# DLRM tower: the product ring goes from 6 buffers to 5, the ring of transposed embeddings from 22 to 24

## The chip, the cores and the metric

The kernel runs on one core of one Trainium2 chip. The metric is the device time of one execution, in microseconds; lower is better. A core has a matrix engine (TensorE, PE in the rows; its weight loads are listed apart as PEld), VectorE (DVE), ScalarE (ACT), GpSimd (POOL), and SyncE (SP), which only starts transfers here. Each engine runs its own instructions in order, and engines wait for each other through counting semaphores.

## The reference

There are 2048 samples and 32 tables; each sample takes one row of 64 numbers from every table. For each of the 496 pairs of tables there is a 64x64 matrix, and the pair's score is row times matrix times row. The scores and 16 dense numbers go through a small network.

```python
e = jnp.stack([tbl_0[ids[:, 0]], ..., tbl_31[ids[:, 31]]], axis=1)        # 2048 x 32 x 64
row_idx, col_idx = np.triu_indices(32, k=1)
z = jnp.einsum('bpe,fpe,bpf->bp', e[:, row_idx, :], kernel, e[:, col_idx, :])   # 2048 x 496
h = jnp.concatenate([z, dense_ctx], axis=1)
h = jnp.maximum(h @ W_top1 + b_top1, 0.0)
h = jnp.maximum(h @ W_top2 + b_top2, 0.0)
y = h @ W_top3
```

Everything is float32.

## The kernel before

The samples go in 4 **chunks** of 512. The tables go in 16 pairs of tables, q = 0 to 15. GpSimd gathers the rows of a pair with 8 indirect DMAs; TensorE turns them (`turn(c, q)`, four 128x128 transposes into `side_ps`), and ScalarE copies the result into a slot of `xt` (`store`, L456 to L461). `xt` has `XT_RING` = 22 slots, taken in turn by c * 16 + q; `store` waits, for c * 16 + q >= 22, until VectorE has done all units of the chunk whose slot is overwritten (L458, L459).

The scores of a chunk are made in 124 **units**. For a unit TensorE writes two banks of PSUM (`bilinear`, L395 and L396, or L399 to L403 for a "special" unit, L407 and L409 for a "batch" unit), and VectorE multiplies these 1024 columns by the other row of the pair (L577). PSUM holds three such outputs (`y_ps`, `Y_RING` = 3), so the unit g waits for VectorE's product of unit g - 3 (L389).

- 96 of the units are **duos** ("block" or "special"). Their product goes into `products`, a ring of `PRODUCT_RING` = 6 buffers of 128x2x512. Two duos make a **quad**, which `add_up` (L414 to L424) sums over the partitions by four products with a selector, on TensorE into `sum_ps`. The last of these raises `quad_summed`. Before the product of duo d VectorE waits until `(d - PRODUCT_RING) // 2 + 1` quads are summed (L569), for duo d overwrites the product of duo d - PRODUCT_RING.
- 28 of the units are **batch** units. Their product goes into a ring of its own (`batch_products`), and ScalarE sums it with 16 instructions (`sum_batch`, L529). They have no part in `quad_summed`.

The order on TensorE is written out by tables. `UNIT` is the order of the units. `SUMS_AFTER` says after which unit which quads are summed: from unit 23 of the first chunk on it is always two quads at once, after the duo with number 4k+1, or, where a batch unit follows this duo, after that batch unit. The two quads are 2k-2 and 2k-1, so they hold the duos 4k-4 to 4k-1. The stretch from one such pair of sums to the next is called a **cycle** below, S is the time at which its first sum starts, and u1 is the first unit behind the sums. In each chunk the sums stand behind the units 1, 5, 11, 17, 23, 29, 34, 39, 45, 50, 56, 61, 66, 72, 77, 83, 88, 93, 99, 104, 109, 113, 117 and 121 (the first chunk has single sums at other places before its unit 23). Behind units 11 to 104 the unit right before the sums is a batch unit; behind the others it is a duo.

`SIDE_AT` puts the **side jobs** (the turns, and the network of the chunk before) next to the sums: at most one between the last unit and the sums, and one between the sums and u1. In chunks 1 to 3 a job stands between sums and u1 behind the units 1, 11, 23, 29, 34, 39, 45, 61, 72, 83 and 104, and in all chunks but the last also 113, 117 and 121; in the first chunk behind 23, 29, 34, 45, 61, 72, 83, 104, 113, 117 and 121. Behind the other sums u1 follows at once.

The order of one cycle is thus: sums of two quads, a side job or none, then 4 duos with one batch unit behind them (u1, u2, u3, u4, B5), or 4 duos with two (u1, u2, B3, u4, u5, B6), or 4 duos alone. The duo 4k+1 is always the last duo of the cycle: u4, or u5 where B3 stands among them.

Of the kernel before, what the change touches and what calls it, by code (L numbers as in the profile page):

```python
# [16 lines left out]
PAIRS = F // 2  # L17
KEPT = 4
ROW_RING = 3
XT_RING = 22  # L20
Y_RING = 3
PRODUCT_RING = 6
BATCH_RING = 3
Z_RING = 4
SPECIALS = PAIRS // 4
# [142 lines left out]
def dlrm_tower(nc, ids, tables, pair_kernel, dense, w1, b1, w2, b2, w3, out):  # L168
    with ExitStack() as ctx:
# [6 lines left out]
        def sb(name, shape, dt=F32):  # L176
            return ctx.enter_context(nc.sbuf_tensor(name, shape, dt))

        kernel_sb = sb("kernel_sb", [P, len(STORED), 2 * E])
        xt = sb("xt", [P, XT_RING, N])  # L180
        special = sb("special", [P, 2, N])
        kept_rows = sb("kept_rows", [P, 2, TILES, 2 * KEPT, E])
        rows = sb("rows", [P, ROW_RING, TILES, 2, E])
        products = sb("products", [P, PRODUCT_RING, 2, N])
        batch_products = sb("batch_products", [P, BATCH_RING, 2, 2 * KEPT, E])
# [45 lines left out]
        def x_of(c, q):  # L231
            return xt[:, (c * PAIRS + q) % XT_RING]

# [66 lines left out]
        def _(pe):  # L300
# [113 lines left out]
            def add_up(c, quad):  # L414
# [5 lines left out]
                for m in range(4):  # L420
                    last = nc.tensor.matmul(sum_ps[32 * m:32 * m + 32, :], selector[:, 30 - 2 * s:62 - 2 * s],  # L421
                                            products[:, (2 * g + m // 2) % PRODUCT_RING, m % 2, :],
                                            start=(s == 0), stop=(s == Z_QUADS - 1))
# [28 lines left out]
        def _(act):  # L452
# [3 lines left out]
            def store(c, q):  # L456
                k = SIDE["turn", c, q]
                if c * PAIRS + q >= XT_RING:  # L458
                    act.wait_ge(unit_multiplied, ((c * PAIRS + q - XT_RING) // PAIRS + 1) * UNITS)  # L459
                act.wait_ge(side_ready, k + 1)  # L460
# [89 lines left out]
        def _(dve):  # L550
# [5 lines left out]
            for g in range(CHUNKS * UNITS):  # L556
# [10 lines left out]
                else:  # L567
                    if duos >= PRODUCT_RING:
                        dve.wait_ge(quad_summed, (duos - PRODUCT_RING) // 2 + 1)  # L569
                    if kind == "block":  # L570
                        by = x_of(c, s).unsqueeze(1).to_broadcast([P, 2, N])
                    else:
                        dve.wait_ge(special_kept, 4 * (c * SPECIALS + s + 1))
                        by = special[:]
                    into = products[:, duos % PRODUCT_RING]
                    duos += 1
# [46 lines left out]
```

## Time and profile before

| | us |
|---|---|
| median of 3 runs (lowest to highest) | 855.78 (855.71 to 855.85) |
| the profiled execution | 855.71 |
| its span, first to last instruction | 853.9 |
| TensorE busy | 792.5 (93%) |
| VectorE busy | 571.5 (67%) |
| ScalarE busy | 536.9 (63%) |
| GpSimd busy | 484.0 (57%) |

The busy time of TensorE is modelled: neighbouring matmuls overlap in the rows, so it says how long the engine had work in hand, not how hard it worked. The rows below are from the same profiled execution. Times at the start of a row of a timeline are microseconds from the start of the span.

### The profile page before, as it was taken

To read this page: it belongs to the slowest core of one execution; us is meant where nothing else is said; L and a number is where in the kernel's file an instruction comes from. 1 tells how busy PE (TensorE), PEld (TensorE's weight loads), DVE (VectorE), ACT (ScalarE), POOL (GpSimd) and SP (SyncE) were. 2 spreads that over 40 slices of the span, in tenths; PEclk is the share of its full clock that TensorE was granted. 3 is DMA by queue.
4 is the path that set the end of the run, shared out by engine and by line. 5 is a ranking of instruction groups with operands and counts; after the bars stand their busy time and mean duration, and the time that the engine had idled before them with its cause. 6 is when DMAs were issued, how large, how long until landed. Compare 5 with 4: busy or idle time off the path is not lost.

```text
span 853.9 us, 13664 instructions
## 1 busy us (share of the span) xinstructions
PE 792.5 (93%) x4064; PEld 280.0 (33%) x4064; DVE 571.5 (67%) x499; ACT 536.9 (63%) x3757; POOL 484.0 (57%) x518
## 2 busy tenths in 40 slices
PE   0448889999999999999999999999999999999998
PEld 0113323333333333333333333333343333333333
DVE  0126677888757756888766656788867565788860
ACT  0016959877428847887526858687734867777802
POOL 6777777777676553477766573377766574120000
PEclk9968999999999999999999999999999999999999
DMA  9511111111111010011111110011111111000000
GB/s 339 179 26 27 27 28 27 27 28 29 25 25 25 21 21 13 16 27 28 27 24 25 21 28 13 10 27 28 27 24 26 20 27 19 4 10 1 2 1 0
DMA packets 21890, 27.82 MB, mean 33 GB/s; under 512 B 11060, under 2 KB 11316, under 8 KB 21688
## 3 DMA queue, kind: packets, MB, share of 16 engines
q0 software_dynamic: 16384, 16.81, 10.0%
q1 hardware_dynamic: 5432, 10.14, 3.3%
q8 instruction: 32, 0.52, 0.2%
q14 instruction: 42, 0.34, 0.1%
HBM read 26.91 MB, written 0.01 MB: 32 GB/s over the span
## 4 chain that ended last, share of the span: by engine, by line
PE 84%; POOL 10%; issue 3%; ACT 2%; DMA 1%; DVEq 0%; DVE 0%
PE y_ps L395 36%; PE sum_ps L421 19%; PE y_ps L407 12%; POOL rows L273 6%; PE side_ps L330 5%; POOL kept_rows L273 4%; PE side_ps L311 3%; PE side_ps L337 3%; ACT batch_products L529 2%; PE y_ps L399 2%; PE y_ps L354 1%; PE y_ps L363 1%; PE side_ps L344 1%; PE y_ps L396 1%; PE y_ps L358 0%
## 5 line engine op out<-in xcount | busy, mean ns | idle before, releaser
L577 DVE TENSOR_TENSOR products<-y_ps,xt 128x1024 f32<-128x1024 f32 x368 | 430.1, 1218 | 240.8 <-PE y_ps L396 240.8
L273 POOL DMA_INDIRECT rows<-tbl_dram,idx x384 | 362.3, 944 | 228.2 <-PE side_ps L311 116.7
L529 ACT ACTIVATE batch_products<-batch_products 128x64 f32<-128x64 f32 x1792 | 428.7, 243 | 40.8 <-DVE batch_products L577 40.4
L395 PE MATMUL y_ps<-xt,kernel_sb 64*128 64x512 f32 x736 | 363.4, 620 | 10.7 <-ACT xt L454 10.7
L396 PE MATMUL y_ps<-xt,kernel_sb 64*128 64x512 f32 x736 | 363.4, 620 | 0.0
L529 ACT ACTIVATION_READ_ACCUMULATOR batch_products<-batch_products 128x1 f32 x1792 | 338.7, 189 | 0.0
L395 PEld LDWEIGHTS y_ps<-xt,kernel_sb 64*128 64x128 f32 x736 | 127.9, 189 | 200.7 <-issue 101.5
L421 PE MATMUL sum_ps<-products,selector 128*32 128x512 f32 x1536 | 190.3, 600 | 1.3 <-DVE products L577 1.3
L273 POOL DMA_INDIRECT kept_rows<-tbl_dram,idx x128 | 121.0, 945 | 40.2 <-issue 38.1
L577 DVE TENSOR_TENSOR batch_products<-y_ps,kept_rows 128x1024 f32<-128x1024 f32 x112 | 136.1, 1215 | 0.5 <-PE y_ps L409 0.5
L396 PEld LDWEIGHTS y_ps<-xt,kernel_sb 64*128 64x128 f32 x736 | 127.5, 189 | 0.0
L454 ACT ACTIVATE xt<-side_ps 128x512 f32<-128x512 f32 x64 | 37.7, 589 | 138.5 <-PE side_ps L311 130.5
L407 PE MATMUL y_ps<-kernel_sb,xt 64*128 64x512 f32 x224 | 121.4, 622 | 0.1
L409 PE MATMUL y_ps<-kernel_sb,xt 64*128 64x512 f32 x224 | 121.5, 623 | 0.0
L421 PEld LDWEIGHTS sum_ps<-products,selector 128*32 128x32 f32 x1536 | 40.7, 109 | 125.6 <-issue 107.8
L407 PEld LDWEIGHTS y_ps<-kernel_sb,xt 64*128 64x128 f32 x224 | 37.3, 187 | 72.3 <-DVE batch_products L577 28.3
L311 PE MATMUL side_ps<-identity,rows 128*128 128x128 f32 x192 | 32.0, 290 | 14.9 <-DMA rows<-tbl_dram,idx 14.9
L311 PE MATMUL side_ps<-identity,kept_rows 128*128 128x128 f32 x64 | 12.3, 323 | 32.2 <-DMA kept_rows<-tbl_dram,idx 32.2
L454 ACT ACTIVATE special<-xt 64x512 f32<-64x512 f32 x64 | 40.2, 628 | 2.6
L311 PEld LDWEIGHTS side_ps<-identity,rows 128*128 128x128 f32 x192 | 20.4, 142 | 54.5 <-issue 35.0
L409 PEld LDWEIGHTS y_ps<-kernel_sb,xt 64*128 64x128 f32 x224 | 37.3, 187 | 0.0
L330 PE MATMUL side_ps<-z_sb,w_sb 128*128 128x512 f32 x72 | 34.1, 610 | 0.0
(45 smaller groups left out, 243.7 us busy)
## 6 DMA issues: line engine op xcount, KB each, us to landing
kernel_sb<-pair_kernel_dram SPq DMA_DIRECT2D x15, 512.0 KB, 11.1
rows<-tbl_dram,idx POOLq DMA_INDIRECT x384, 2.4
kept_rows<-tbl_dram,idx POOLq DMA_INDIRECT x128, 2.4
w_sb<-w_dram SPq DMA_DIRECT2D x1, 1024.0 KB, 18.2
w_sb<-w_dram SPq DMA_DIRECT2D x1, 512.0 KB, 17.9
kernel_sb<-pair_kernel_dram SPq DMA_DIRECT2D x1, 256.0 KB, 3.0
idx<-ids_dram SPq DMA_DIRECT2D x1, 192.0 KB, 6.6
z_batch<-dense_dram SPq DMA_DIRECT2D x4, 32.0 KB, 2.0
```

The costliest lines, as they stand in the source:

```text
L273: pool.indirect_dma_start(rows_of(c, q, t)[:, h, :], None, tables[j], bass.IndirectOffsetOnAxis(ap=idx[:, c, t, j:j + 1], axis=0)).then_in ...
L311: last = nc.tensor.transpose(side_ps[:, t * P:(t + 1) * P], rows_of(c, q, t).rearrange("p h e -> p (h e)"), identity[:])
L330: last = nc.tensor.matmul(tower_bank(c, 1, n), w1_sb[:, kb, n * P:n * P + P], z_of(c, kb), start=(kb == 0), stop=(kb == 3))
L337: last = nc.tensor.matmul(tower_bank(c, 2, n), w2_sb[:, kb, n * P:n * P + P], h1_sb[:, kb, :], start=(kb == 0), stop=(kb == 3))
L395: nc.tensor.matmul(y[:, 0, :], kernel_sb[low, d, :], x_of(c, q)[low, :], start=True, stop=True)
L396: last = nc.tensor.matmul(y[:, 1, :], kernel_sb[high, d, :], x_of(c, q)[high, :], start=True, stop=True)
L407: nc.tensor.matmul(y[:, 0, :], x_of(c, s)[low, samples], kernel_sb[low, d:d + KEPT, :].rearrange("p d f -> p (d f)"), start=True, stop=True)
L409: last = nc.tensor.matmul(y[:, 1, :], x_of(c, s)[high, samples], kernel_sb[high, d:d + KEPT, :].rearrange("p d f -> p (d f)"), start=True, ...
L421: last = nc.tensor.matmul(sum_ps[32 * m:32 * m + 32, :], selector[:, 30 - 2 * s:62 - 2 * s], products[:, (2 * g + m // 2) % PRODUCT_RING, ...
L454: return nc.scalar.activation(dst, src, ACT.Copy)
L529: last = nc.scalar.activation(product, product, ACT.Copy, accum_out=z_batch[:, t, column:column + 1])
L577: nc.vector.tensor_tensor(into, y[:], by, ALU.mult).then_inc(unit_multiplied, 1)
```

## The change

Two constants change places in memory. `xt` gets two more slots of 2 KB per partition, and `products` loses one buffer of 4 KB per partition; the buffers between the two move up by 4 KB, and all later ones keep their addresses. The order of the instructions on every engine stays the same. What the constants enter is the slot numbers and two waits: that of `store` on `unit_multiplied`, L459, and that of VectorE on `quad_summed`, L569.

```diff
-XT_RING = 22
+XT_RING = 24
 Y_RING = 3
-PRODUCT_RING = 6
+PRODUCT_RING = 5
```

The lines in which they stand, unchanged:

```python
                if c * PAIRS + q >= XT_RING:
                    act.wait_ge(unit_multiplied, ((c * PAIRS + q - XT_RING) // PAIRS + 1) * UNITS)
...
                    if duos >= PRODUCT_RING:
                        dve.wait_ge(quad_summed, (duos - PRODUCT_RING) // 2 + 1)
```

## Rows read from the trace of the kernel before

**Rows 1.** The page: busy us (share) xinstructions of each engine, and the granted clock.
```profile
PE 792.5 (93%) x4064; PEld 280.0 (33%) x4064; DVE 571.5 (67%) x499; ACT 536.9 (63%) x3757; POOL 484.0 (57%) x518
...
PEclk9968999999999999999999999999999999999999
```

**Rows 2.** Waits: engine, line, waited for: us in total, times, longest us.
```profile
DVE products L577 <- PE y_ps L396: 240.8, 104, 30.3
...
PEld y_ps L395 <- DVE products L577: 72.9, 127, 0.8
...
PEld y_ps L407 <- DVE batch_products L577: 28.3, 34, 0.9
```

**Rows 3.** Timeline of PE, sums to sums: start us, us, engine, line, operation.
```profile
157.31 1.92 PE L421 MATMUL sum_ps<-products,selector 128*32 128x512 f32 x16
159.16 0.69 PE L395 MATMUL y_ps<-xt,kernel_sb 64*128 64x512 f32 x1
...
162.75 0.69 PE L395 MATMUL y_ps<-xt,kernel_sb 64*128 64x512 f32 x1
...
163.88 0.69 PE L407 MATMUL y_ps<-kernel_sb,xt 64*128 64x512 f32 x1
...
164.94 1.50 PE L421 MATMUL sum_ps<-products,selector 128*32 128x512 f32 x12
```

**Rows 4.** Timeline of DVE in that cycle.
```profile
160.34 2.35 DVE L577 TENSOR_TENSOR products<-y_ps,xt 128x1024 f32<-128x1024 f32 x2 [0.96 <-PE y_ps L396]
162.61 1.21 DVE L577 TENSOR_TENSOR batch_products<-y_ps,kept_rows 128x1024 f32<-128x1024 f32 x1
163.74 2.35 DVE L577 TENSOR_TENSOR products<-y_ps,xt 128x1024 f32<-128x1024 f32 x2
```

**Rows 5.** Timeline of PE, second chunk, a turn between sums and u1, then without.
```profile
376.55 1.93 PE L421 MATMUL sum_ps<-products,selector 128*32 128x512 f32 x16
378.41 0.66 PE L311 MATMUL side_ps<-identity,rows 128*128 128x128 f32 x4
...
383.64 1.92 PE L421 MATMUL sum_ps<-products,selector 128*32 128x512 f32 x16
385.49 0.69 PE L395 MATMUL y_ps<-xt,kernel_sb 64*128 64x512 f32 x1
...
386.03 0.59 PE L395 MATMUL y_ps<-xt,kernel_sb 64*128 64x512 f32 x1
...
387.31 0.59 PE L395 MATMUL y_ps<-xt,kernel_sb 64*128 64x512 f32 x1
...
388.17 0.59 PE L395 MATMUL y_ps<-xt,kernel_sb 64*128 64x512 f32 x1
...
389.08 0.69 PE L407 MATMUL y_ps<-kernel_sb,xt 64*128 64x512 f32 x1
...
390.14 1.92 PE L421 MATMUL sum_ps<-products,selector 128*32 128x512 f32 x16
```

**Rows 6.** Timeline of DVE in these two cycles.
```profile
380.17 4.62 DVE L577 TENSOR_TENSOR products<-y_ps,xt 128x1024 f32<-128x1024 f32 x4 [1.34 <-PE y_ps L396]
384.71 1.22 DVE L577 TENSOR_TENSOR batch_products<-y_ps,kept_rows 128x1024 f32<-128x1024 f32 x1
386.67 4.62 DVE L577 TENSOR_TENSOR products<-y_ps,xt 128x1024 f32<-128x1024 f32 x4 [0.75 <-PE y_ps L396]
```

**Rows 7.** Timeline of PE, first chunk: the sum of one quad alone.
```profile
53.39 1.06 PE L421 MATMUL sum_ps<-products,selector 128*32 128x512 f32 x8
```

**Rows 8.** Timeline of DVE around the sums at 214.47, with a duo before them.
```profile
214.40 2.34 DVE L577 TENSOR_TENSOR products<-y_ps,xt 128x1024 f32<-128x1024 f32 x2
217.50 4.62 DVE L577 TENSOR_TENSOR products<-y_ps,xt 128x1024 f32<-128x1024 f32 x4 [0.75 <-PE y_ps L396]
```

**Rows 9.** Timeline of PE, second chunk, around unit 50: a job before the sums.
```profile
327.44 3.70 PE L337 MATMUL side_ps<-h_sb,w_sb 128*128 128x512 f32 x8
331.08 1.92 PE L421 MATMUL sum_ps<-products,selector 128*32 128x512 f32 x16
```

**Rows 10.** Timeline of DVE at the same place.
```profile
327.85 1.22 DVE L577 TENSOR_TENSOR batch_products<-y_ps,kept_rows 128x1024 f32<-128x1024 f32 x1
334.11 2.36 DVE L577 TENSOR_TENSOR products<-y_ps,xt 128x1024 f32<-128x1024 f32 x2 [5.05 <-PE y_ps L396]
```

**Rows 11.** Waits of ACT for PE and DVE, in total over the span.
```profile
ACT xt L454 <- PE side_ps L311: 130.5, 34, 16.6
ACT batch_products L529 <- DVE batch_products L577: 40.4, 26, 5.1
...
ACT xt L454 <- DVE products L577: 8.0, 2, 4.0
```

**Rows 12.** Timeline of ACT: one of the two waits in the last row above.
```profile
424.04 0.60 ACT L454 ACTIVATE xt<-side_ps 128x512 f32<-128x512 f32 x1 [3.98 <-DVE products L577]
```

**Rows 13.** Waits of PE for ACT, 120 to 850 us.
```profile
PE y_ps L395 <- ACT xt L454: 6.6, 4, 1.6
```

## The prediction

> **What bounds the kernel now.** The page comes first: TensorE has work in hand for 93% of the span at a granted clock of nine tenths or more in all slices but two near the start, the others stay at 67% or less [rows 1]. So the end is set by TensorE's program, and by whatever holds it up. The waits show what holds it: the weight loads of the units wait for VectorE's products 127 and 34 times in these two groups alone, at most 0.9 us each, while VectorE waits 104 times for TensorE, 240.8 us in all [rows 2]. Neither engine is the bound alone. In the timelines of a cycle the reader sees how they take turns. All times from here on count from S, the start of a cycle's sums.
>
> A cycle with one batch unit and nothing between sums and u1 [rows 5, 6]: S is 383.64. TensorE starts u1 at S + 1.85. Its second pass starts at 386.03 and lasts 0.59, to 386.62, and VectorE starts at 386.67: it follows TensorE by 0.05. So VectorE has u1 at S + 3.03, after 0.75 of waiting. From there it goes back to back. Four products and the start of the fifth are 384.71 - 380.17 = 4.54 apart, a step of 1.135 each, though one alone lasts 1.22. Its u2 ends at 386.67 + 1.135 + 1.22 = 389.02, and TensorE starts B5, which needs u2's place in PSUM, at 389.08: TensorE follows VectorE by 0.06. The next sums start 1.06 behind B5, at 390.14. The cycle is 6.50. So from S + 3.03 on VectorE is the bound and TensorE its follower: a product u1 that comes later moves the next sums by the same amount.
>
> A cycle with two batch units is the same [rows 3, 4]: VectorE has u1 at 160.34, again S + 3.03, and B3 at 162.61, which ends at 163.83; TensorE starts B6 at 163.88 and the sums at 164.94. The cycle is 7.63.
>
> With a turn between sums and u1, VectorE has u1 at 380.17, S + 3.62 [rows 5, 6], and its wait is longer, 1.34.
>
> **The change, part by part.**
>
> **The longer ring of embeddings: nothing.** The wait of `store` differs where c * 16 + q - 22 and c * 16 + q - 24 fall in different chunks, or where one is below zero. These are turns 6 and 7 of chunks 1, 2 and 3, six waits. Before, they ask for all units of the chunk before; they stand behind unit 11 of their own chunk, and TensorE could not start unit 3 of that chunk without the last product of the one before. So all six are met long before, and taking them away gives nothing. ScalarE's waits agree: for `xt` it waits for the transposes, 130.5 us, and for VectorE twice, 8.0 us in all [rows 11]. One of these two is at 424.04, with the turns of chunk 2 that stand at the end of chunk 1 [rows 12]. That is a turn 1, not a 6 or 7: there only chunk 0 is asked for, and the row's releaser is inferred from a neighbour that ended then.
>
> **The shorter ring of products: a new wait.** Duo d waited for (d - 6) // 2 + 1 quads, and now waits for (d - 5) // 2 + 1. For even d that is the same number. For odd d it is one more. d = 4k+3 now needs quad 2k-1, which TensorE has summed before it even starts the duo 4k+2, so that is met. d = 4k+1 now needs quad 2k-2, and this is the first of the two sums that stand behind it on TensorE, behind the batch unit too. So the last duo of every cycle, which VectorE took when its columns were ready, now waits until the first sum ends. What is queued behind it on VectorE is the batch unit, and then u1. There is no deadlock in it: the first sum holds duos 4k-4 and 4k-3, which VectorE has done.
>
> When does that gate open? One sum of a quad alone takes 1.06 [rows 7], and VectorE follows TensorE by 0.05, so at S + 1.11. Before, with a batch unit at the end, VectorE took the last duo earlier: in the first of the two cycles the fourth product starts at 380.17 + 3 x 1.135 = 383.58, S - 0.06, and the batch unit at 384.71, S + 1.07 [rows 6]. The gate delays this duo by 1.17. It then runs to the batch unit at S + 2.245 and is free for u1 at S + 1.11 + 2 x 1.135 = S + 3.38. What that costs depends on when u1's columns come:
>
> - batch unit last, nothing before u1: they come at S + 3.03. u1 is 0.35 late, 1.17 less the 0.82 that VectorE stood idle. TensorE feels it as soon as VectorE is the bound: u4 can start at 3.38 + 1.22 + 0.06 = 4.66, before it was 388.17, S + 4.53; B5 at 3.38 + 1.135 + 1.22 + 0.06 = 5.79, before S + 5.44 [rows 5]; the sums at 6.85. With two batch units B6 needs B3: 3.38 + 2 x 1.135 + 1.22 + 0.06 = 6.93, sums at 7.99. Both are 0.35 longer. The places in PSUM in between are free in time: u2 needs the gated duo, 1.11 + 1.22 + 0.06 = 2.39, and starts a unit ahead of u3; u3 needs the batch unit, 2.245 + 1.28 = 3.53, and starts at 387.31, S + 3.67 [rows 5].
> - batch unit last, a turn before u1: S + 3.62 against 3.38. It is hidden with 0.24 to spare. A job of layer 2 there hides more.
> - a duo last: at 214.47 VectorE starts the second of two products at 215.5, S + 1.07, and u1 at 217.50, S + 3.03 [rows 8]. The gated duo starts at 1.11 and is done by 2.33. Nothing.
> - a job before the sums does not help: the gate counts from S. Behind unit 50 of the second chunk the job runs from 327.44, the sums start at 331.08 and VectorE has u1 at 334.11, S + 3.03 [rows 9, 10]. It stood idle for 5.05 and the last duo had been done long before; now that duo waits through the job, and u1 is 0.35 late here too.
>
> How many cycles pay? By the order of the program those with a batch unit last and nothing before u1: behind units 50, 56, 66, 77, 88, 93 and 99 of all four chunks, behind 39 of the first and behind 17 of the other three: 28 + 1 + 3 = 32. In the first chunk before unit 23 single sums come earlier, so there the quads asked for are done. No cycle hands its delay on twice, for VectorE stands idle before each gate. So 32 x 0.35 = **11.2 us**.
>
> **ScalarE** gets the gated batch product up to 1.17 later. It waits for such products 40.4 us already [rows 11], and needs what it sums only three batch units on. It makes TensorE wait four times, 6.6 us, for an `xt` [rows 13], at turn 11; there it comes from the copy of the bank of sums, which counts from S as before. I take nothing, and keep 4 us as the bound above: a wait of that kind once more per chunk, at most 1 us of it.
>
> The bounds of the gate: VectorE might start with the end of the sum or a little ahead of its modelled end, 1.00 to 1.06 in place of 1.11, which gives 0.24 to 0.30 a cycle, 8 to 10 us; or, as far as its 1.22 goes, later, see the third rival.
>
> The sum against the profiled execution: its span is 853.9, and 855.71 - 853.9 = 1.8 lies around it. 853.9 + 11.2 = 865.1, the execution 866.9. The median of the runs is 0.07 above the profiled one, so **867.0 us**.
>
> **The rivals.**
>
> 1. **The gate opens early enough, and nothing is slower.** If VectorE may start by S + 0.76, then 0.76 + 2 x 1.135 = 3.03 and the idle time before u1 swallows the whole. For it: 0.75 to 0.96 of idle time stands there in every such cycle [rows 4, 6]. Against it: the sum of one quad takes 1.06, and its semaphore comes with its last matmul. The price is 0, 855.8 us. Chance 0.06, in which stands also that the wait is met for a reason that I don't see.
> 2. **The gate opens late.** If the first sum's end is seen only with that of the second, 1.92 after S [rows 5], u1 can start at 1.97 + 2.27 = 4.24. The 32 cycles pay 1.21 each, 38.7, and those with a turn before u1 pay 0.62: 27 in chunks 1 to 3 and 5 in the first behind unit 39, 32 x 0.62 = 19.8. Together 58.5, so 914 us. Against it: the two quads raise the semaphore one by one. The point from which turn cycles join in is S + 1.35. Chance 0.05.
> 3. **VectorE does not overlap behind the gate.** The two products then take 1.22 each instead of 1.135: 1.11 + 2.44 = 3.55, 0.52 a cycle, 16.6 us, 872.4 us. Every back-to-back pair in the timelines overlaps [rows 4, 6], also where each had its own wait to meet. Chance 0.03. The Trainium skill, page "VectorE: DVE Perf Modes", section "The DRAIN you can't avoid", says that the next operation does not start until the pipe is empty; read as an end-to-start rule it would give this rival's time, while the rows have the next start 0.085 before the end.
> 4. **ScalarE turns late** and TensorE waits for `xt` in more places: up to 870 to 877. Chance 0.04.
> 5. **Fewer waits help.** The six waits of `store` would have to be worth over 11 us; ScalarE's whole waiting for VectorE at `xt` is 8.0 [rows 11]. Chance 0.01.
>
> **How the numbers follow.** The forecast, 864 to 870, has 0.81; the rivals 0.06, 0.05, 0.03, 0.04 and 0.01. The range goes from 863.5, a gate at S + 1.00, to 872.5, which takes in the third rival and half of the fourth: about 0.85 stands in it. A measurement here can tell about 0.2%, 1.7 us, from no change. Slower by more than that: 0.93. Within it: 0.06. Faster: 0.01.
>
> **What would show it.** VectorE's last duo of a cycle starts 1.11 behind the start of the sums, with a wait named on TensorE's line 421, which the waits of before don't have. u1 stands at S + 3.38 in the 32 cycles and at S + 3.62 behind a turn. The cycle of 6.50 becomes 6.85, and that of 7.63 becomes 7.98; the cycles with a turn and those with a duo last keep their length. VectorE's busy time is unchanged. The turns 6 and 7 stand as before against their neighbours. The prediction is wrong if cycles with a turn grow, if the 32 don't, or if ScalarE makes TensorE wait more than four times behind the first chunk's start.

## The result and the profile after

| | before | after |
|---|---|---|
| median | 855.77 us (855.71 to 855.85, 4 runs) | 871.23 us (869.72 to 871.24, 4 runs) |
| the profiled execution | 855.71 | 872.61 |
| its span | 853.9 | 870.8 |

The ratio is 1.0176, 95% interval 1.0158 to 1.0194: slower by 15.5 us where 11.2 were forecast. Executions of either kernel lie on steps about 1.5 us apart: of the 38 runs of the kernel before, 4 of them in the table and 34 brought along by the experiments, 20 are at 855.6 to 856.0, 14 at 857.0 to 857.3 and 4 at 858.5 to 858.8; the changed kernel has 869.72, 871.2 three times, and 872.61 in the profiled one. Lowest against lowest is 14.0 us.

The page after, busy time and granted clock:

```profile
span 870.8 us, 13663 instructions
...
PE 806.7 (93%) x4064; PEld 274.5 (32%) x4064; DVE 576.7 (66%) x499; ACT 537.4 (62%) x3757; POOL 484.0 (56%) x518
...
PEclk9979989999999999999999999999999999999999
```

VectorE does the same products, of 1219 ns each against 1218. That it is busy for 576.7 us against 571.5 [rows 1] comes from overlap that is lost: 332 products start before the one ahead of them has ended, where 387 did. The waits after (engine, line, waited for: us in total, times, longest us):

```profile
DVE products L577 <- PE sum_ps L421: 157.1, 83, 6.6
...
DVE products L577 <- PE y_ps L396: 100.8, 35, 30.4
...
PEld y_ps L395 <- DVE products L577: 87.2, 173, 0.8
ACT batch_products L529 <- DVE batch_products L577: 63.0, 32, 6.2
...
PEld y_ps L407 <- DVE batch_products L577: 43.4, 66, 0.9
...
PE y_ps L395 <- ACT xt L454: 10.8, 10, 1.7
```

The first row did not exist before [rows 2]: 83 times VectorE waits for a sum. TensorE's weight loads wait for VectorE 173 and 66 times in the two groups that had 127 and 34. The timeline shows why. TensorE, sums to sums, the same place as [rows 5]:

```profile
392.28 1.92 PE L421 MATMUL sum_ps<-products,selector 128*32 128x512 f32 x16
394.14 0.69 PE L395 MATMUL y_ps<-xt,kernel_sb 64*128 64x512 f32 x1
...
397.03 0.69 PE L395 MATMUL y_ps<-xt,kernel_sb 64*128 64x512 f32 x1
...
398.16 0.69 PE L407 MATMUL y_ps<-kernel_sb,xt 64*128 64x512 f32 x1
...
399.22 1.07 PE L421 MATMUL sum_ps<-products,selector 128*32 128x512 f32 x8
```

And VectorE there:

```profile
393.49 1.23 DVE L577 TENSOR_TENSOR products<-y_ps,xt 128x1024 f32<-128x1024 f32 x1 [1.19 <-PE sum_ps L421]
394.63 1.22 DVE L577 TENSOR_TENSOR batch_products<-y_ps,kept_rows 128x1024 f32<-128x1024 f32 x1
395.76 3.48 DVE L577 TENSOR_TENSOR products<-y_ps,xt 128x1024 f32<-128x1024 f32 x3
```

The last duo of the cycle starts at S + 1.21, after 1.19 of waiting for the sum; the batch unit at S + 2.35; u1 at S + 3.48, where it was S + 3.03. B5 follows at S + 5.88 (5.44 before), and the cycle is 399.22 - 392.28 = 6.94 where it was 6.50. One cycle earlier a turn stands ahead of u1. TensorE, then VectorE:

```profile
385.20 1.92 PE L421 MATMUL sum_ps<-products,selector 128*32 128x512 f32 x16
387.05 0.66 PE L311 MATMUL side_ps<-identity,rows 128*128 128x128 f32 x4
```
```profile
386.40 1.23 DVE L577 TENSOR_TENSOR products<-y_ps,xt 128x1024 f32<-128x1024 f32 x1 [1.19 <-PE sum_ps L421]
387.54 1.22 DVE L577 TENSOR_TENSOR batch_products<-y_ps,kept_rows 128x1024 f32<-128x1024 f32 x1
388.81 3.49 DVE L577 TENSOR_TENSOR products<-y_ps,xt 128x1024 f32<-128x1024 f32 x3
```

The gate is at S + 1.20 here too, but u1 is at S + 3.61, as before, and the cycle is 392.28 - 385.20 = 7.08, as 383.64 - 376.55 = 7.09 was [rows 5]. Over the whole span the starts of the sums, set against those of before, shift by 0.42 to 0.45 behind each of the 32 places that the prediction lists and, from unit 39 of the first chunk on, by at most 0.01 anywhere else. In the first chunk these are 8 steps, 3.49 us in all; in the others 24 steps, 10.44 us.

That is 13.93 of the 16.9 us between the spans. The other 2.96 are there already at unit 39 of the first chunk, whose sums start at 122.36 where they started at 119.40; 2.84 of them arise between the sums of unit 34 and those of unit 39. The stretches around it, after and then before (stretch: us, busy us of PE, PEld, DVE, ACT and POOL with their counts, granted clock, DMA share, GB/s):

```profile
109.00:113.50 4.50, 2.48 (x20) 0.42 (x16) 2.93 (x3) 0.43 (x4) 3.34 (x4) 1.00 0.12 26
113.50:120.50 7.00, 6.26 (x16) 2.92 (x18) 2.45 (x2) 4.41 (x33) 5.16 (x6) 0.51 0.14 27
120.50:125.00 4.50, 4.50 (x30) 1.38 (x28) 2.66 (x3) 0.00 (x0) 3.59 (x4) 1.00 0.16 29
```
```profile
113.50:120.50 7.00, 6.33 (x36) 2.60 (x40) 4.57 (x5) 4.41 (x33) 5.17 (x7) 1.00 0.13 27
```

In 7 us TensorE did 16 matmuls instead of 36: its granted clock was at its lower level of 1.2 GHz (0.51 in the row), right after it had stood for 2.76 us waiting for gathered rows. In the profiled execution of before the wait is there too, 2.81 us, and the clock stays at 2.4 GHz (1.00).

### The profile page after: what moved, and what is told of

It is laid out like the page before. It is cut to its first block, busy times and chain, and to the rows that moved or that the text cites. A ratio compares the mean times of both kernels' runs of the same rounds, so it can differ in the third digit from the quotient of the medians.

```text
span 870.8 us, 13663 instructions
## 1 busy us (share of the span) xinstructions
PE 806.7 (93%) x4064; PEld 274.5 (32%) x4064; DVE 576.7 (66%) x499; ACT 537.4 (62%) x3757; POOL 484.0 (56%) x518
## 4 chain that ended last, share of the span: by engine, by line
PE 84%; POOL 9%; issue 3%; ACT 2%; DMA 1%; DVEq 0%; DVE 0%
PE y_ps L395 36%; PE sum_ps L421 19%; PE y_ps L407 12%; POOL rows L273 6%; PE side_ps L330 5%; POOL kept_rows L273 3%; PE side_ps L311 3%; PE side_ps L337 3%; ACT batch_products L529 2%; PE y_ps L399 2%; PE y_ps L354 1%; PE y_ps L363 1%; PE side_ps L344 1%; PE y_ps L396 1%; PE y_ps L358 0%
## 5 line engine op out<-in xcount | busy, mean ns | idle before, releaser
L577 DVE TENSOR_TENSOR products<-y_ps,xt 128x1024 f32<-128x1024 f32 x368 | 437.0, 1219 | 260.0 <-PE sum_ps L421 157.1
L395 PE MATMUL y_ps<-xt,kernel_sb 64*128 64x512 f32 x736 | 371.7, 626 | 11.3 <-ACT xt L454 10.8
L396 PE MATMUL y_ps<-xt,kernel_sb 64*128 64x512 f32 x736 | 371.7, 626 | 0.0
L395 PEld LDWEIGHTS y_ps<-xt,kernel_sb 64*128 64x128 f32 x736 | 124.7, 189 | 217.1 <-issue 97.1
L396 PEld LDWEIGHTS y_ps<-xt,kernel_sb 64*128 64x128 f32 x736 | 124.2, 189 | 0.0
L407 PEld LDWEIGHTS y_ps<-kernel_sb,xt 64*128 64x128 f32 x224 | 35.7, 186 | 76.1 <-DVE batch_products L577 43.4
L409 PEld LDWEIGHTS y_ps<-kernel_sb,xt 64*128 64x128 f32 x224 | 35.7, 186 | 0.0
```

The lines of the kernel that those rows point to most:

```text
L395: nc.tensor.matmul(y[:, 0, :], kernel_sb[low, d, :], x_of(c, q)[low, :], start=True, stop=True)
L396: last = nc.tensor.matmul(y[:, 1, :], kernel_sb[high, d, :], x_of(c, q)[high, :], start=True, stop=True)
L407: nc.tensor.matmul(y[:, 0, :], x_of(c, s)[low, samples], kernel_sb[low, d:d + KEPT, :].rearrange("p d f -> p (d f)"), start=True, stop=True)
L409: last = nc.tensor.matmul(y[:, 1, :], x_of(c, s)[high, samples], kernel_sb[high, d:d + KEPT, :].rearrange("p d f -> p (d f)"), start=True, ...
L577: nc.vector.tensor_tensor(into, y[:], by, ALU.mult).then_inc(unit_multiplied, 1)
```

## The experiments

**The product ring alone.**

```diff
-PRODUCT_RING = 6
+PRODUCT_RING = 5
```

> PRODUCT_RING 5 with XT_RING left at 22: the product half of the change alone. My theory (the gate on the last duo of each cycle is the whole cost, the embedding ring gives nothing): the same as the changed kernel, 869.7 to 872.6 us, with the 32 cycles longer by 0.43 to 0.44. Rival (the two longer slots give or cost something by themselves, through the six waits or through the shifted addresses): more than 2 us away from the changed kernel.

Measured: 871.16 us (869.74 to 871.22), ratio 1.0162 (1.0140 to 1.0184). The same steps as the changed kernel, to 0.02 us at the lowest. The two slots more of `xt` show no effect. The other half alone, 24 slots with 6 product buffers, was not tried.

**The wait alone.**

```diff
-                    if duos >= PRODUCT_RING:
-                        dve.wait_ge(quad_summed, (duos - PRODUCT_RING) // 2 + 1)
+                    if duos >= 5:
+                        dve.wait_ge(quad_summed, (duos - 5) // 2 + 1)
```

> Both rings as before (6 and 22), so all addresses as before, but VectorE waits for quad_summed as if the ring had 5 buffers. My theory (the wait alone costs it): 869.7 to 872.6 us. Rival (where the buffers lie, or which slot a product goes to, matters): 855.8 us, or somewhere between.

Measured: 871.21 us (871.19 to 872.74), ratio 1.0174 (1.0152 to 1.0196). With every buffer where it was, the wait costs the whole. Addresses and slots show no part in it.

**The wait in the first chunk alone**, `slack = 5 if c == 0 else 6` in place of the 5:

> Rings as before; the stricter wait in the first chunk alone, 8 of the 32 cycles that pay. By the gate alone: 855.8 + 8 x 0.435 = 859.3 us. My theory is that the changed kernel's excess over 855.8 + 32 x 0.435 = 869.7 us comes from the first 120 us, where TensorE waits for gathers and its granted clock falls after such a wait: so this kernel should show 859.3 in some runs and 1.4 to 3 us more in others, up to 862.3. Rival (the excess comes from later): 859.3 in every run, within 0.2.

Measured: 860.78 us median; 859.12 once, 860.75 to 860.95 four times. **The wait in the other chunks alone**, `slack = 6 if c == 0 else 5`:

> Rings as before; the stricter wait in chunks 1 to 3 alone, 24 of the 32 cycles. Theory: 855.8 + 24 x 0.435 = 866.2 us in every run, within 0.2, and no lower clock anywhere that the kernel before doesn't have, since the first chunk is left as it was. Rival (the excess comes from later than the first chunk): 866.2 in some runs and 1.4 to 3 us more in others.

Measured: 867.70 us median; 866.31 once, 867.69 to 867.76 three times. The lowest of each is where the count of cycles puts it: 859.3 and 866.2 were expected. The costs add up per cycle. The theory of the excess was right on the place, but the change is not needed for it. The profiled executions of both runs lie one step up, and both have it at unit 39 of the first chunk, whose sums start at 121.11 and 120.98 where they started at 119.40. The same stretch as above, for the first and then for the second of the two:

```profile
113.50:120.50 7.00, 6.17 (x22) 2.88 (x24) 3.25 (x3) 4.41 (x33) 5.17 (x7) 0.76 0.14 26
```
```profile
113.50:120.50 7.00, 6.29 (x24) 2.88 (x24) 3.41 (x3) 4.41 (x33) 5.17 (x7) 0.76 0.14 27
```

The mean granted clock is 0.76 there, so one step is about half of the stretch at the lower level, and the two steps of the changed kernel's profiled execution are the whole of it. The profiled executions of the two experiments above have 0.76 there too, with sums 1.5 us late at unit 39. But it comes without the late gate of the first chunk too: with that chunk as before, three of four runs still have 1.4 us more, and the runs of the kernel before that came with these two show it too, 857.3 twice and 858.8 once.

**The two waits of VectorE in the other order.** The gate opened at 1.20 where the forecast had 1.11.

```diff
@@ block.vector, on the changed kernel @@
-                dve.wait_ge(unit_ready, g + 1)
...
+                dve.wait_ge(unit_ready, g + 1)
                 nc.vector.tensor_tensor(into, y[:], by, ALU.mult).then_inc(unit_multiplied, 1)
```

> The changed kernel with VectorE's two waits in the other order: first for the sum (quad_summed), then for the columns (unit_ready). In the changed kernel the last duo of a cycle starts 1.20 behind the start of the sums, 0.13 behind the modelled end of the first sum at 1.07, where VectorE follows a unit's modelled end by 0.05. Theory A (the 0.13 is the price of the second of two waits): the gate then opens at about 1.12, each of the 32 cycles costs 0.35, and the time is 32 x 0.08 = 2.6 us below the changed kernel's, 867 to 868.6 us. Theory B (the sum's end itself is seen that late, the modelled end is off): the gate stays at 1.20, 869.7 to 872.6 us.

Measured: 871.20 us (871.1 to 871.3), ratio 1.0172 (1.0155 to 1.0189). The time says B, but the timeline says something of each. TensorE, then VectorE:

```profile
390.87 1.92 PE L421 MATMUL sum_ps<-products,selector 128*32 128x512 f32 x16
...
397.74 1.92 PE L421 MATMUL sum_ps<-products,selector 128*32 128x512 f32 x16
```
```profile
392.00 1.22 DVE L577 TENSOR_TENSOR products<-y_ps,xt 128x1024 f32<-128x1024 f32 x1 [1.12 <-PE sum_ps L421]
393.15 1.22 DVE L577 TENSOR_TENSOR batch_products<-y_ps,kept_rows 128x1024 f32<-128x1024 f32 x1
394.28 3.47 DVE L577 TENSOR_TENSOR products<-y_ps,xt 128x1024 f32<-128x1024 f32 x3
```

The gate is at S + 1.13, u1 at S + 3.41, and the cycle is 6.87 instead of 6.94: theory A holds for the gate, by 0.07. But the wait for the columns is now the second one, and where VectorE waits for columns it starts 0.07 later: behind a turn u1 is at S + 3.69 instead of 3.62, and those cycles grow by about 0.07. The 32 cycles now cost 0.36 each, 11.6 in all, and 33 others 2.3 together: 13.9, as in the changed kernel.

**The sums ahead of the batch unit**, with the rings of the change:

```diff
-            elif duos % 4 == 2 and (p == UNITS - 1 or UNIT[p + 1][0] != "batch"):
+            elif duos % 4 == 2:
```

> The changed kernel (rings of 5 and 24), but the two sums always stand right behind the duo 4k+1, ahead of the batch unit that followed it. The wait is the same and just as late. Theory (the gate costs only because two products, the last duo and the batch unit, must be done between it and u1): with one product behind the gate VectorE is free at 1.20 + 1.14 = S + 2.34, before the next columns at S + 3.03, so the 0.44 a cycle is gone: 855.8 us, give or take 2 for the side jobs that move by a unit. Rival (a late gate costs whatever stands behind it): near the changed kernel's 869.7 to 871.2.

Measured: 847.55 us (847.52 to 848.43), ratio 0.990 (0.9883 to 0.9916). The cost of the wait is gone, and another 8 us with it. TensorE, then VectorE:

```profile
377.60 1.92 PE L421 MATMUL sum_ps<-products,selector 128*32 128x512 f32 x16
379.45 0.69 PE L407 MATMUL y_ps<-kernel_sb,xt 64*128 64x512 f32 x1
...
383.04 0.69 PE L395 MATMUL y_ps<-xt,kernel_sb 64*128 64x512 f32 x1
...
384.10 1.49 PE L421 MATMUL sum_ps<-products,selector 128*32 128x512 f32 x11
```
```profile
375.27 4.75 DVE L577 TENSOR_TENSOR products<-y_ps,xt 128x1024 f32<-128x1024 f32 x4
380.63 1.23 DVE L577 TENSOR_TENSOR batch_products<-y_ps,kept_rows 128x1024 f32<-128x1024 f32 x1 [0.60 <-PE y_ps L409]
381.77 3.48 DVE L577 TENSOR_TENSOR products<-y_ps,xt 128x1024 f32<-128x1024 f32 x3
```

The fourth of the 4 products ends at 380.02, so it starts at 378.80, S + 1.20: the gate is as late as in the changed kernel. But only this duo stands behind it, and the next columns come at S + 3.03. The cycle is 6.50. The 8 us come from elsewhere. The edit moves more than the sums: the side jobs stand next to them, so many move by a unit, and turn 10 of every chunk, which stood behind the sums of unit 34, now stands behind those of unit 38. From the first sums of the second chunk (237.00, before 240.30) on, chunks 1 to 3 are 1.6 shorter each, and TensorE's waits for `xt` of 1.6 us, four of them before [rows 13], are gone from the answer for 120 to 850 us. ScalarE's rows show what went with them. Before, it summed a batch product between the copy of the bank of sums and that of turn 11; now turn 11 comes first. ScalarE in the second chunk, before and then in this order:

```profile
320.59 0.60 ACT L454 ACTIVATE z_sb<-sum_ps 128x512 f32<-128x512 f32 x1 [3.16 <-PE sum_ps L421]
321.08 0.25 ACT L529 ACTIVATE batch_products<-batch_products 128x64 f32<-128x64 f32 x1
...
324.90 0.58 ACT L454 ACTIVATE xt<-side_ps 128x512 f32<-128x512 f32 x1
```
```profile
316.14 0.60 ACT L454 ACTIVATE z_sb<-sum_ps 128x512 f32<-128x512 f32 x1 [1.40 <-PE sum_ps L421]
316.76 0.60 ACT L454 ACTIVATE xt<-side_ps 128x512 f32<-128x512 f32 x1
```

From the one copy to the other it was 4.31 and is 0.62. This order of ScalarE was not varied by itself. The first chunk gains 3.3, about half of it that wait. The other half lies ahead of unit 45: turn 10, which waited 2.8 us for its rows at 114.17, now starts at 117.83 and waits for none.

**The same order with the rings of before** (6 and 22):

> The rings of before (6 and 22) with the two sums right behind the duo 4k+1. With 5 and 24 this order took 847.5 us; its cycles of 6.50 and 7.63 were those of the kernel before, and its gain sat in TensorE's four waits of 1.6 us for a turned embedding and in one wait for gathers. Theory (the length of the product ring is free in this order): 847.5 us, within 0.3. Rival (the gate still costs something there, or the longer embedding ring helped): 1 us or more away.

Measured: 847.55 us (847.51 to 848.43), ratio 0.9892 (0.9875 to 0.9908). No difference from 5 and 24 buffers. In this order the sixth buffer is free to give away.

**One sum at a time**, with 5 and 24, then with 6 and 22:

```diff
-            elif duos % 4 == 2 and (p == UNITS - 1 or UNIT[p + 1][0] != "batch"):
-                upto = c * QUADS + duos // 2 - 1
+            elif duos % 2 == 0:
+                upto = min(c * QUADS + duos // 2 - 1, CHUNKS * QUADS - 2)
```

> The changed kernel (rings of 5 and 24) with one sum at a time: behind every second duo the quad before it is summed, in place of two sums behind every fourth. No duo then waits for a sum that stands behind it on TensorE. VectorE's idle 0.75 to 0.96 in front of u1, which comes from 1.85 us of sums in a row, should shrink. TensorE alone would need 4 or 5 units of 0.86 and two sums of 0.93 to 1.0, so 6.2 to 6.4 for the cycle of 6.50, and 7.1 to 7.3 for that of 7.63. Theory (sums in a row starve VectorE): 840 to 852 us. Rival (each sum now waits for a product that VectorE has only just in hand, and TensorE stands instead): 856 us or more.

> The same with the rings of before (6 and 22). Since with single sums neither ring makes VectorE wait, it should be within 0.2% of the run with 5 buffers. If the sixth buffer still matters, it is faster by more than that.

Measured: 855.18 us (855.07 to 856.97), ratio 0.9984 (0.9974 to 0.9994), and 855.16 us (855.10 to 855.17), ratio 0.9984 (0.9974 to 0.9993). The length of the ring is without effect here too. The 840 to 852 of the theory were not reached, and the rival's 856 or more did not come either. Most of the side jobs move with the sums here as well, so against the kernel before these two runs change more than the sums. TensorE in the run with 6:

```profile
372.37 1.06 PE L421 MATMUL sum_ps<-products,selector 128*32 128x512 f32 x8
...
375.62 0.59 PE L395 MATMUL y_ps<-xt,kernel_sb 64*128 64x512 f32 x1
...
376.14 1.07 PE L421 MATMUL sum_ps<-products,selector 128*32 128x512 f32 x8
```

From one sum to the next it is 3.77 where three units stand between, so 7.54 for what took 7.63; but 3.77 + 2.91 = 6.68 for what took 6.50. Two sums apart hold TensorE for 1.0 each, two in a row for 1.85. Nor does TensorE stand ahead of the sum, as the rival had it: the unit's last pass runs until 376.21 by its row.

**A larger dose.** All buffers as before, `duos >= 4` and `(duos - 4) // 2 + 1`:

> All buffers as before, VectorE waits as if the ring had 4: now the duo 4k too waits for the first sum of its cycle. The same mechanism, a dose larger. Theory: the gate is at S + 1.20 with three products behind it, so u1 starts at 1.20 + 3 x 1.14 = S + 4.61. The 32 cycles cost 1.58 each, 50.6; the 32 with a turn ahead of u1 cost 4.61 - 3.62 = 1.0 each, 32; those with a duo last and nothing ahead of u1, about 10, cost 0.45 each, 4.5. Together about 87, so 940 to 945 us. Rival (VectorE is only briefly the bound, and a longer delay of it is partly made good later): under 900.

Measured: 936.8 us (936.0 and 937.5), ratio 1.0929 (1.0906 to 1.0952). TensorE, then VectorE, a cycle with two batch units:

```profile
424.68 1.92 PE L421 MATMUL sum_ps<-products,selector 128*32 128x512 f32 x16
433.87 1.92 PE L421 MATMUL sum_ps<-products,selector 128*32 128x512 f32 x16
```
```profile
425.88 2.35 DVE L577 TENSOR_TENSOR products<-y_ps,xt 128x1024 f32<-128x1024 f32 x2 [2.32 <-PE sum_ps L421]
428.15 1.21 DVE L577 TENSOR_TENSOR batch_products<-y_ps,kept_rows 128x1024 f32<-128x1024 f32 x1
429.28 2.34 DVE L577 TENSOR_TENSOR products<-y_ps,xt 128x1024 f32<-128x1024 f32 x2
```

The gate is at S + 1.20, u1 at S + 4.60, the cycle 9.19 instead of 7.63, so 1.56 more where 1.58 was expected. The whole is 81 us where 87 were expected, below the 940 that I had as the lower end. Set against those of before, the starts of the sums say which terms were too large. The 32 cycles pay 50.0 in all, where 50.6 were expected. The 32 with a turn ahead of u1 pay 26.6 instead of 32: 24 pay 0.98, the four behind unit 61 pay 0.77, and the four behind unit 45, where TensorE waits for turn 11 in any case, pay nothing. Those with a duo last and nothing ahead of u1 pay 3.3 instead of 4.5. The rest, 1.6, is the clock step at unit 39 again, with 0.76 granted.

## Why the prediction came out as it did

- **The longer embedding ring gives nothing.** Right: the run without it is the same to 0.02 us.
- **One new wait, on the last duo of each cycle, for the first of two sums behind it.** Right: 83 waits on line 421, and the wait alone gives the whole cost.
- **Which cycles pay.** Right: the 32, and no other. Those with a turn ahead of u1, and those with a duo last, kept their length. The job before the sums hid nothing, as said: the steps behind units 50 and 17 are there.
- **What each pays: 0.35.** This term was mis-sized. It measured 0.435. The step that failed is "VectorE follows TensorE by 0.05, so at S + 1.11". That latency was read from a wait for columns. For this gate it is 0.13 to 0.14 (S + 1.20 against the modelled end of 1.06 to 1.07), of which 0.07 is the price of being the second of two waits, as the run with the waits swapped shows. 32 x 0.435 = 13.9 instead of 11.2. Behind the gate VectorE ran in steps of 1.14 and 1.13; the step of 1.22, third rival, whose sum of 872.4 lies near the measured median, did not occur. It took a sentence of the Trainium skill, page "VectorE: DVE Perf Modes", section "The DRAIN you can't avoid", as end to start. The same section calls the gap "start-to-start" and adds that an operation that is not held starts earlier. The rows of after agree with that: products of 1.22 start 1.14 and 1.13 apart, as they overlapped before.
- **The rest, 1.5 us of the median, was not in the sum at all.** It took 855.8 as the time from which to count. The executions shown until then all lay on one step, and the step of 1.5 us that half of the later runs of that kernel have was not to be seen in them. The traces show what it is: a stretch of lower granted clock behind the wait of 2.8 us for gathers, ahead of unit 39 of the first chunk. The granted clock of 113.5 to 120.5 us is 1.00 in the profiled execution of before, 0.76 in those of the first four experiments, one step up, and 0.51 in that of the changed kernel, two steps up. The wait is in all six. What decides between them stays open, and so does whether the late gate makes the step more likely. Of the 17 executions of the kernels with the late gate in chunks 1 to 3 (the changed one and the first, second and fourth experiment), 12 lie one step up and 2 lie two; of the 38 of the kernel before, 14 and 4. The fourth experiment leaves the first chunk alone and has the step as well.
- **ScalarE.** Right: it waits more for batch products, 63.0 against 40.4 [rows 11], and TensorE waits for its `xt` no more than it did, 10 times and 10.8 us over the whole span where it was 10.7, and four times from 120 us on, as before [rows 13].
- The other rivals: the gate did not open before S + 0.76, nor with the second sum.

The forecast's own 864 to 870 missed the median by 1.2; the range of 863.5 to 872.5 held it. That was luck in part: the upper end was there for the third and the fourth rival, and neither occurred. For a gate somewhat later than S + 1.11 the prediction had no term, and for the clock none either.

## What to carry to other kernels

When a ring is shortened, write out for each buffer which instruction now waits, and for which, and where that one stands in the order of its own engine: the wait is free if the releaser is issued well ahead, and here it stood behind. Then count what is queued behind the waiting instruction against the idle time ahead of the next input; one product behind the gate cost nothing and two cost 0.44 us, so moving the batch unit to the other side of the sums removed the cost without giving the buffer back. A latency read from one kind of wait is not that of another: take the nearest row as one bound and add a tenth of a microsecond for the other.

## What the runs showed of the hardware

- An instruction of VectorE with two semaphores to wait for starts 0.07 us later when the one that comes last is waited for second in the program: 1.20 against 1.13 behind the start of the sums, and 3.69 against 3.62 for columns.
- A sum of four column groups is seen by VectorE 0.06 to 0.07 behind its modelled end even as the first wait, a pair of row groups 0.05.
- After the same wait of 2.7 to 3.1 us near 114 us TensorE's granted clock fell to 1.2 GHz in the profiled executions of seven kernels and stayed at 2.4 GHz in that of the kernel before. Nearly seven microseconds at the lower level cost 2.8 us, about half of that time 1.3 to 1.8.
